# A decoder layer on one core: ScalarE normalises batches 1 to 3, w1 is transposed around batch 0, the last batch's largest values are read from PSUM

## The diff under test

ScalarE gets a function `normal(b)` for batches 1 to 3, which computes `h * rstd + shift`; VectorE computes `shift = -mean * rstd` instead of normalising. Jobs 4 and 5 of the weights move ahead of batch 0, 6 and 7 behind it, job 3 ahead of it on ScalarE. GpSimd takes the power of the weights' maximum between jobs 2 and 3. For batch 3 VectorE reduces the two PSUM banks, and ScalarE's copy of each bank waits for that. The first QKV matmul waits for the first scaled weight alone.

```diff
+        shift = sb("shift", [P, NT])
...
-        WEIGHTS_AFTER = ((), (4, 5), (6, 7), ())
+        WEIGHTS_BEFORE, WEIGHTS_AFTER = (4, 5), ((6, 7), (), (), ())
...
-            for n in range(WJ):
-                _, hi, lo = job_views(n)
-                gp.wait_ge(w_raw_done, n + 1)
-                gp.wait_ge(w_hi_done, n + 1)
-                gp.tensor_tensor(lo, raw_weights(n), hi.bitcast(F32), ALU.subtract).then_inc(w_lo_done, 1)
-
+            def low_weights(jobs):
+
+                for n in jobs:
+                    _, hi, lo = job_views(n)
+                    gp.wait_ge(w_raw_done, n + 1)
+                    gp.wait_ge(w_hi_done, n + 1)
+                    gp.tensor_tensor(lo, raw_weights(n), hi.bitcast(F32), ALU.subtract).then_inc(w_lo_done, 1)
+
+            low_weights(range(QKV_JOBS))
             gp.wait_ge(wmax_ready, 1)
             gp.wait_ge(filled, 4)
             gp.tensor_tensor(wpow[:, :], wmax[:, :], powers[:, 1, :], ALU.pow).then_inc(wpow_ready, 1)
+            low_weights(range(QKV_JOBS, WJ))
...
+            def normal(b):
+
+                act.wait_ge(shifted, b)
+                if b >= 2:
+                    act.wait_ge(turned, 2 * (b - 1))
+                for t in range(b * TT, (b + 1) * TT):
+                    act.activation(z[:, b % 2, t % TT, 0:C], h[:, t, :], ACT.Identity, scale=rstd[:, t:t + 1],
+                                   bias=shift[:, t:t + 1]).then_inc(z_done, 1)
+
...
-            high_weights(range(2, 3))
+            high_weights(range(2, 4))
+            high_weights(WEIGHTS_BEFORE)
             for b in range(BATCH):
+                if b:
+                    normal(b)
                 twice(b)
-                if b == 0:
-                    high_weights(range(3, 4))
                 if b + 1 < BATCH:
                     roots(b + 1)
                 for k in (2 * b, 2 * b + 1):
                     act.wait_ge(turned, k + 1)
+                    if b == BATCH - 1:
+                        act.wait_ge(xmax_steps, k - BATCH + 2)
                     act.activation(xT[:, k % 2, b * SEQ:(b + 1) * SEQ], ps[:, k % 4, :], ACT.Copy).then_inc(untied, 1)
                 high_weights(WEIGHTS_AFTER[b])
...
-                if b >= 2:
-                    dve.wait_ge(turned, 2 * (b - 1))
-                for t in here:
-                    normal(z[:, b % 2, t % TT, :], h[:, t, :], t, z_done)
                 if b == 0:
+                    for t in here:
+                        normal(z[:, 0, t, :], h[:, t, :], t, z_done)
...
                 else:
+                    dve.scalar_tensor_tensor(shift[:, b * TT:(b + 1) * TT], mv[:, b * TT:(b + 1) * TT, 0], -1.0, y,
+                                             ALU.mult, ALU.mult).then_inc(shifted, 1)
                     largest(b - 1)
-            largest(BATCH - 1)
-
-            dve.wait_ge(xmax_steps, BATCH)
+            for c in range(2):
+                k = 2 * (BATCH - 1) + c
+                dve.wait_ge(turned, k + 1)
+                dve.tensor_reduce(xmax_b[:, c:c + 1, BATCH - 1], ps[:, k % 4, :], AX.X, ALU.max,
+                                  apply_absolute_value=True).then_inc(xmax_steps, 1)
+
+            dve.wait_ge(xmax_steps, BATCH + 1)
...
             turn_weights(range(4))
+            turn_weights(WEIGHTS_BEFORE)
...
-                        if b + tile == 0 and i == 0:
-                            pe.wait_ge(w_scaled, 2)
+                        if b + tile == 0 and i in (0, 2):
+                            pe.wait_ge(w_scaled, w + 1)
```

More of the change, by code:

```diff
@@ L177, in decoder_layer @@
         wq_in, wp_in, w1_in, small_in, w2_in = (sem(n) for n in ("wq_in", "wp_in", "w1_in", "small_in", "w2_in"))
-        consts = sem("consts")
+        consts, shifted = sem("consts"), sem("shifted")
         stats_done, aggr_done, rstd_steps, z_done = (sem(n) for n in ("stats_done", "aggr_done", "rstd_steps", "z_done"))
```

## What the kernel has to compute

```python
h = weight[x]                                    # x 4 x 512, h 4 x 512 x 192
n = layernorm(h)
s = round_pow2(abs(n).max(axis=(0, 1)) ** 0.35 / abs(qkv_w).max(axis=0) ** 0.65)
qkv = (n / s) @ (qkv_w * s).T + qkv_b            # 12 heads of 16
h = h + softmax(q @ k.T / 4) @ v @ proj_w.T + proj_b
h = h + gelu(layernorm(h) @ w1.T + b1) @ w2.T    # w1 768 x 192, w2 192 x 768
```

## Where the time went without the edit

| | before |
|---|---|
| median of 3 runs, us | 315.71 (315.08 to 318.17) |
| profiled execution, us | 315.86 |
| its span, us | 313.7 |
| mean granted TensorE clock | 0.962 |
| TensorE busy | 264.1 us, 84% |
| VectorE busy | 216.1 us, 69% |
| ScalarE busy | 174.2 us, 56% |
| GpSimd busy | 78.9 us, 25% |

### Its profile

How to read it: one execution, slowest core, us unless ns; L and a number is a source line. 1 busy time by engine, 2 the same in 40 slices (tenths; PEclk the granted TensorE clock), 3 DMA queues, 4 the chain that set the end, 5 groups by cost and what they waited for, 6 DMA issues and landing times.

```text
span 313.7 us, 4373 instructions
## 1 busy us (share of the span) xinstructions
PE 264.1 (84%) x1518; PEld 153.7 (49%) x1518; DVE 216.1 (69%) x435; ACT 174.2 (56%) x245; POOL 78.9 (25%) x127
## 2 busy tenths in 40 slices
PE   0323439948789999999999999999997999999995
PEld 0323328725442333333233333333535898998985
DVE  2369867988867998998988989888557462451101
ACT  2431758934256776877867767767483613405040
POOL 5775415640456011011011011030031212020000
PEclk9999958978879999999999999999999999999999
DMA  4750002487645544422322000000000001010101
GB/s 104 184 153 22 0 2 74 128 268 234 191 125 142 144 121 125 119 54 67 105 59 77 5 2 2 2 2 2 2 2 0 0 2 51 0 46 7 49 3 50
DMA packets 16356, 21.37 MB, mean 68 GB/s; under 512 B 5238, under 2 KB 12878, under 8 KB 16334
## 3 DMA queue, kind: packets, MB, share of 16 engines
q1 hardware_dynamic: 15386, 19.37, 21.4%
q0 software_dynamic: 768, 1.57, 2.1%
q10 hardware_dynamic: 180, 0.15, 0.1%
HBM read 14.56 MB, written 6.29 MB: 66 GB/s over the span
## 4 chain that ended last, share of the span: by engine, by line
PE 66%; DVE 15%; issue 5%; POOL 5%; DMA 4%; ACT 4%; SPq 2%; DVEq 0%; POOLq 0%; ACTq 0%
PE ps L918 13%; PE ps L950 12%; PE ps L939 11%; PE ps L1036 10%; PE ps L1025 9%; PE ps L1014 3%; DVE z L652 2%; DVE negmax L734 2%; DVE prob L758 2%; POOL h L431 2%; DMA prob<-in_L_ffn_in_weight_dram 2%; PE ps L1105 2%; PE ps L997 2%; DVE parts L760 2%; PE ps L1116 2%
## 5 line engine op out<-in xcount | busy, mean ns | idle before, releaser
L734 DVE TENSOR_REDUCE negmax<-ps 128x1 f32<-128x512 f32 x192 | 123.5, 685 | 18.7 <-PE ps L918 18.1
L577 ACT ACTIVATE prob<-ps 128x1024 f32<-128x1024 f32 x96 | 93.1, 1022 | 37.0 <-PE ps L939 37.0
L950 PE MATMUL ps<-prob,VU 128*32 128x512 f32 x384 | 51.1, 604 | 0.0
L918 PE MATMUL ps<-KS,QS 112*128 112x512 bf16 x96 | 32.3, 406 | 9.4 <-DVE negmax L734 8.3
L618 ACT ACTIVATE parts<-ps,b 128x512 f32<-128x512 f32 x24 | 16.5, 689 | 41.6 <-PE ps L1025 41.4
L1036 PE MATMUL ps<-w,parts 128*128 128x192 f32 x192 | 32.2, 326 | 0.0
L1036 PEld LDWEIGHTS ps<-w,parts 128*128 128x128 f32 x192 | 31.1, 190 | 0.1
L918 PE MATMUL ps<-hid_lo,hid_hi 112*128 112x512 bf16 x96 | 28.9, 382 | 0.0
L400 POOL CAST mparts<-negmax 128x16 bf16<-128x16 f32 x12 | 2.7, 221 | 100.9 <-DVE negmax L734 92.0
L939 PE MATMUL ps<-hid_hi,hid_lo 115*128 115x512 bf16 x96 | 24.9, 379 | 0.1
L939 PE MATMUL ps<-QS,KS 115*128 115x512 bf16 x96 | 24.7, 379 | 0.0
(11 more groups left out here) (135 smaller groups left out, 439.7 us busy)
## 6 DMA issues: line engine op xcount, KB each, us to landing
qk_parts<-parts SPq DMA_DIRECT2D x12, 384.0 KB, 3.5
QS<-qk_parts SPq DMA_DIRECT2D x42, 64.0 KB, 2.3
KS<-qk_parts SPq DMA_DIRECT2D x42, 64.0 KB, 2.2
hid_hi<-qk_parts SPq DMA_DIRECT2D x42, 64.0 KB, 2.2
hid_lo<-qk_parts SPq DMA_DIRECT2D x42, 64.0 KB, 2.2
out_dram<-h SPq DMA_DIRECT2D x4, 384.0 KB, 2.3
prob<-in_L_ffn_in_weight_dram SPq DMA_DIRECT2D x1, 576.0 KB, 5.9
w<-in_L_ffn_out_weight_dram SPq DMA_DIRECT2D x1, 576.0 KB, 6.1
```

Of the source, the lines that this page charges most:

```text
L577: act.activation(prob[:, kt, 2 * pair:2 * pair + 2, :], ps[:, 2 + 2 * pair:4 + 2 * pair, :], ACT.Exp).then_inc(p_ready, 1)
L734: dve.tensor_reduce(negmax[:, bass.ds(unit, 1), t, head].rearrange("p o -> p o"), ps[:, max_bank(TT * head + t, early), :], AX.X, ALU.max, ...
L918: mm(ps[:, max_bank(j, early), :], QS[b % 2][g][0:STACK, head, t * P:(t + 1) * P], KS[b % 2][g][0:STACK, head, :], start=True, stop=True). ...
L950: last = mm(ps[head * TILE_COLS:(head + 1) * TILE_COLS, 6, :], VU[g][:, kt, head, :], prob[:, kt, head, :], start=kt == 0, stop=kt == KT - 1)
```

## A guess before measuring

The chain of normalising, transposing and reducing batches to the overall maximum bounds the first 44 us. Gains of 4, 1.3, 1 to 2 and 0.4, about 7 us, give at most 308.7; with 2 us given back, 310.5 us, range 308 to 314.

## Timing with the edit

The kernel now needs 0.73% more time.

| | before | after |
|---|---|---|
| median, us | 316.12 (313.54 to 318.17, 11 runs) | 318.22 (315.32 to 323.25, 11 runs) |
| ratio to before | 1 | 1.0073, 95% interval 1.0041 to 1.0104 |
| profiled execution, us | 315.86 | 318.01 |
| its span, us | 313.7 | 315.9 |
| TensorE busy, us | 264.1 | 266.9 |

The kernel became 0.7% slower. The difference is made ahead of the overall maximum: it is there at 43.17 + 0.16 = 43.33 us instead of 40.90 + 0.16 = 41.06, 2.27 us later, and what follows it takes 272.6 us of the span in both kernels. The first QKV matmul begins at 46.05 us instead of 44.02.

What follows compares the result with a forecast made beforehand.

Steps and rivals of the forecast that it cites:

- VectorE is held while GpSimd's run lasts: Batch 1: VectorE's four normalisations take 5.49 us, one 4620 ns against a median of 372, held during GpSimd's subtractions.
- Batch 1 would end near 24.8 us instead of 28.8, a gain of 4: Normalisation of batch 1, ahead of the overall maximum: moved from VectorE to ScalarE, it gains 4 us.
- Holds of small steps in batches 2 and 3 give back 2 us in the likeliest case: VectorE's small steps fall into GpSimd's longer run; one held delays the chain by 1 to 3 us, 2 us likeliest.
- the strongest way to the other side: Batch 2's first small step, at about 25 us, is held until GpSimd finishes at 32.4; time about 315 us.
- ScalarE needs 339 ns for a normalisation, 1.4 us for four: ScalarE's normalisations should need about the 339 ns of its other 128x192 operation each, 1.4 us for four.
- Taking w1's copies out of ScalarE's queue helps: Between batches: w1's copies leave ScalarE's queue, part of the 1 to 2 us counted for the rest.
- The last batch's reduction gains 1.3 us: End of the chain: a 1.22 us SBUF reduction after the copies becomes two of PSUM overlapping them, gaining 1.3 us.
- The first matmul's wait for half the weights gains 0.4 us: Start of the QKV matmuls, behind the overall maximum: waiting for half the scaled weights gives 0.4 us.

## Afterwards

### Why the prediction was wrong

The forecast was 310.5 us, 308 to 314, with a chance of 0.78 for faster by over 1%; measured was 318.22 us, 0.7% slower than before.

**The main cause.** VectorE's small steps were held while GpSimd subtracted the weights' low parts. In the changed kernel's profile the shift of batch 1 took 3.49 us and the first step of batch 2 took 4.03 us, against 0.16 and 0.17 us undisturbed: 7.2 us of holds on the chain to the overall maximum. The kernel before had one long hold in the same stretch, a normalisation of 4.62 us in place of about 0.37, 4.2 us, and a short one of 0.7 us in batch 2 (1.92 us for its four normalisations, against 1.25 in batch 3). The change took these away and got the two others. With all eight subtractions left out the changed kernel took 311.37 us, 1.7% under the kernel before; with all of them kept, but issued only behind each shift, it took 311.84 us, 1.9% under. So the change without the holds gains, and the holds turn that gain into a loss.

**Step by step.**

- *VectorE is held while GpSimd's run lasts.* Right for the hold that the forecast built its gain on. The failure came one step later, in what else would be held.
- *Batch 1 would end near 24.8 us instead of 28.8, a gain of 4.* This step failed: it ended at 29.00. The four normalisations were moved to ScalarE, but the shift that they now need stayed on VectorE. It was issued at 23.62 us, 0.56 us ahead of the record of GpSimd's first subtraction, and held to 27.10. The forecast looked for held steps in batches 2 and 3 only. With extra transposes for TensorE, and with the QKV subtractions alone, the shift was issued at 23.33 and 23.25 us and got through in 0.16, so this hold comes and goes with a few tenths of a microsecond.
- *Holds of small steps in batches 2 and 3 give back 2 us in the likeliest case.* This is the term that was mis-sized most. The trace of the kernel before had a hold that outlasted four subtractions of 0.97 us in a row, on which the forecast itself rested its gain; carried over to the small steps, it has the first step of batch 2 held until about 32.4 us. The forecast named this as the strongest way to the other side, priced it at 315 us and gave everything but a gain of over 1% a chance of 0.22. It happened, on top of the hold of batch 1: the step was held until 32.59. Leaving the subtractions out brought the maximum 6.26 us earlier, so both holds together cost 6.3 us where the forecast had 2.
- *ScalarE needs 339 ns for a normalisation, 1.4 us for four.* It took 534 ns for one and 1.86 us for four, 0.5 us more in each of three batches. The 339 ns were those of a plain copy of the same shape out of PSUM; here scale and bias come from memory, one per partition, and the input from SBUF. The trace doesn't separate the two.
- *Taking w1's copies out of ScalarE's queue helps.* Right as the chain of waits has it: with w1 alone put back behind batches 1 and 2, w1's transposes and copies took 2.3 us ahead of each of two normalisations, and the kernel took 318.31 us, 1.1% over the kernel before, though its second long hold was gone. But the same move makes GpSimd's run longer: the early w1 alone, with VectorE still normalising, took 321.7 us, 2.1% over, as the four normalisations of batch 1 lasted 9.66 us. Neither half of the change was a gain by itself, and together they still need the subtractions moved.
- *The last batch's reduction gains 1.3 us.* Right: from the end of the last transposes to the overall maximum it took 0.91 us (42.42 to 43.33), against 2.07 (38.99 to 41.06).
- *The first matmul's wait for half the weights gains 0.4 us.* It moved only that matmul. The second one waits for VectorE's low part of the input and begins 3.43 us behind the maximum (46.76), against 3.52 before (44.58).

**What the slower normalisations and transposes are worth.** They are the other possible cause, real but second. Four normalisations took 1.86 us on ScalarE, against 1.25 undisturbed on VectorE; eight transposes took 1.97 us in each batch of the changed kernel, against 1.11 and 1.37 in the last two of the kernel before:

```profile
33.77 1.11 PE L900 MATMUL ps<-ident,z 128*128 128x128 f32 x8 [1.64 <-DVE z L652]
...
37.61 1.37 PE L900 MATMUL ps<-ident,z 128*128 128x128 f32 x8 [2.07 <-DVE z L652]
```

Without the subtractions both are as slow as in the changed kernel, and it still gains 1.7%. By these rows they cost about 3 us against the forecast (three times 0.5 us, and 0.86 + 0.60 us). That is an estimate, and no run took both away; it is about what lies between 311.4 us and the 308.7 that the forecast had without holds. With extra transposes that kept TensorE at work ahead of the last two sets these took 1.50 and 1.11 us, and the kernel took 317.51 us, 0.2% over the kernel before, with an interval of 0.2% under to 0.6% over. That is a hint at about 1.3 us, not a proof.

The Trainium skill bears on the holds in SBUF — State Buffer, section "Who interferes with whom": VectorE and GpSimd share a pair of SBUF ports; a VectorE instruction with two SBUF inputs contends with a GpSimd instruction that reads SBUF, and one in a mode that uses both of VectorE's port pairs contends with GpSimd. This case's trace agrees on the first, with a shift of two SBUF inputs held for 3.49 us; a one-input scalar operation was held for 4.03 us, and the trace doesn't show in which mode it ran. It also agrees on reductions, which the section says never contend on this chip: 1.21 us with and without subtractions beside them. The section has the pair held for one whole instruction; measured, a hold of 4.03 us lasted over several GpSimd instructions of 0.98 us, to the end of the run. The measurement decides. That the shared ports are what holds VectorE is argued from this agreement; the runs show that the subtractions hold it, and not by what path.

### What to carry to other kernels

When work moves off VectorE because GpSimd holds it up, look at what stays behind: a 4-element step on the critical chain was held here as long as a large one, in the worst cases to the end of GpSimd's run of instructions (3.49 and 4.03 us for steps of 0.16 and 0.17). So the length of that run, and which VectorE steps fall into it, is the price, not the size of the steps. Let GpSimd wait for the last small step and work while VectorE reduces, and check that order before adding to GpSimd's run: with all the work kept, this alone took the changed kernel from 318.22 to 311.84 us.

### What the runs showed of the hardware

Four kinds of VectorE operation were held beside GpSimd's subtractions: a scalar operation on a large tensor (4.62 us, 128x192) and on a small one (4.03 us, 128x4), a scalar-tensor-tensor operation (3.49 us, 128x4) and a product of two tensors (4.98 us, 128x4). Reductions (1.21 us), aggregations of the statistics (0.36 to 0.37 us for four) and ScalarE's normalisations (1.86 us for four) were not.

The long holds, of 2 us and more, ended within 0.2 us of the end of a row of three or more subtractions. Two short ones ended earlier, behind the first of two subtractions in a row: the step of 0.50 us in the kernel with w1 put back (it ended at 33.56 us, the run at 34.49), and one normalisation of batch 2 in the kernel before (1.05 us; it ended at 33.72, the run at 34.58). What lets a held step in between two subtractions stays open.

A hold can begin ahead of the record of the first subtraction. Shifts issued 0.56 and 0.49 us ahead of it (the changed kernel, and the one with w1 put back) were held; shifts issued 0.66 and 0.74 us ahead (with extra transposes, and with the QKV subtractions alone) got through in 0.16 us. The power, which follows the first three subtractions on two elements per partition, let the held shift through at its start (27.10 us, the power from 27.04). In one pair of runs what stood behind the power went with the difference: the product of two tensors in the Newton chain, issued at 27.45 us beside the power in both, took 0.14 us where no subtraction followed (the QKV subtractions alone) and 4.98 us where five did (with extra transposes).

The granted TensorE clock did not tell how long the transposes took. These are batch 1's eight transposes in the changed kernel and batch 3's in the kernel without subtractions (busy us of TensorE, its weight loads, VectorE, ScalarE, GpSimd; granted clock; DMA):

```profile
29.00:31.05 2.05, 1.97 (x8) 1.57 (x8) 2.05 (x1) 1.20 (x4) 2.05 (x3) 0.50 0.00 0
```

```profile
34.10:36.20 2.10, 1.97 (x8) 1.57 (x8) 0.71 (x2) 0.53 (x3) 0.00 (x0) 1.00 0.00 0
```

The first shows 0.50, which is 1.2 GHz, the second 1.00, which is 2.4 GHz, and eight transposes took 1.97 us in both. In the changed kernel TensorE had been idle for 8.11 us before batch 1's transposes; with w1 put back it had been idle for 9.03 us at the same place and the clock shows 1.00 there. Why the two differ stays open.
